# Two transformer layers for two batch elements per core: first loads reordered, output products issued in pieces, the closing operations rearranged, operation offsets replanned

**Profile.** One profiled execution on the slowest core, in us unless ns is written; L12 is line 12 of the kernel. 1 busy time (PEld: TensorE's weight loads), 2 busy tenths in 40 slices (PEclk: granted clock), 3 DMA queues, 4 the chain that ended last, 5 costly groups with the idle time before them and its releaser, 6 DMA issues.

```text
span 718.8 us, 15888 instructions; the slowest of 8 cores (710.9 to 718.8 us)
## 1 busy us (share of the span) xinstructions
PE 583.8 (81%) x6260; PEld 394.6 (55%) x6260; DVE 472.1 (66%) x1077; ACT 383.6 (53%) x1112; POOL 167.8 (23%) x231
## 2 busy tenths in 40 slices
PE   2879999987687789998889999767668898777766
PEld 2536776666344345776555777533457544456643
DVE  1467776766789855775655775789844468885542
ACT  0347777774221236784445875445674544778411
POOL 1121112100110744002534000255310134611200
PEclk9999999997699999999999999999989999889797
DMA  8900000000000000000000000020200002100000
GB/s 198 325 34 2 3 2 2 2 2 1 1 0 1 0 1 1 2 3 2 0 2 0 3 2 2 1 51 0 54 2 2 1 0 52 42 12 2 1 15 15
DMA packets 6071, 15.19 MB, mean 21 GB/s; under 512 B 941, under 2 KB 3373, under 8 KB 5486
## 3 DMA queue, kind: packets, MB, share of 16 engines
q1 hardware_dynamic: 5998, 14.18, 7.3%
HBM read 9.99 MB, written 0.52 MB: 15 GB/s over the span
## 4 chain that ended last, share of the span: by engine, by line
PE 61%; DVE 21%; ACT 10%; issue 5%; POOL 2%; DMA 2%; SPq 0%; DVEq 0%; ACTq 0%; POOLq 0%
PE ps L616 11%; PE ps L530 8%; PE ps L571 8%; ACT s_probs L885 5%; PE ps L672 5%; PE ps L647 4%; DVE s_turn L1192 4%; PE ps L686 3%; DVE s_turn L1232 3%; PE ps L705 3%; PE ps L584 3%; PE ps L772 2%; PE ps L603 2%; PE ps L781 2%; DMA s_x<-in_x_dram 2%
## 5 line engine op out<-in xcount | busy, mean ns | idle before, releaser
L885 ACT ACTIVATE s_probs<-ps,s_nm 128x256 f32<-128x256 f32 (+3 forms) x256 | 134.5, 533 | 40.4 <-DVE s_nm L1175 39.2
L1175 DVE TENSOR_REDUCE s_nm<-ps 128x1 f32<-128x256 f32 (+3 forms) x256 | 112.7, 481 | 43.2 <-PE ps L534 43.0
L616 PE MATMUL ps<-s_turn,s_v 128*32 128x128 f32 (+1 forms) x1280 | 91.2, 280 | 16.6 <-DVE s_turn L1192 15.4
L530 PE MATMUL ps<-s_k,s_q 64*128 64x512 f32 (+3 forms) x512 | 97.0, 470 | 2.6 <-ACT s_v L959 1.6
L1192 DVE COPY s_turn<-ps 128x512 f32<-128x512 f32 (+1 forms) x112 | 68.4, 611 | 45.2 <-PE ps L571 45.1
L571 PE MATMUL ps<-ident,s_probs 64*128 64x64 f32 x1536 | 73.4, 233 | 13.2 <-ACT s_probs L885 11.5
L616 PEld LDWEIGHTS ps<-s_turn,s_v 128*32 128x32 f32 (+1 forms) x1280 | 67.7, 124 | 28.9 <-ACT s_turn L905 17.6
L905 ACT COPY s_turn<-ps 128x512 f32<-128x512 f32 (+1 forms) x112 | 58.8, 525 | 44.4 <-PE ps L571 43.9
L571 PEld LDWEIGHTS ps<-ident,s_probs 64*128 64x128 f32 x1536 | 58.1, 141 | 38.4 <-issue 35.5
L1055 POOL TENSOR_TENSOR s_o<-s_turn 128x256 f32<-128x256 f32 x64 | 52.2, 838 | 65.1 <-DVE s_turn L1232 64.9
L1044 POOL COPY s_blank<-s_sums 128x512 f32<-128x512 f32 x32 | 19.9, 621 | 186.4 <-DVE s_sums L1140 186.4
(11 more groups left out here) (167 smaller groups left out, 999.2 us busy)
## 6 DMA issues: line engine op xcount, KB each, us to landing
s_o<-s_v SPq DMA_DIRECT2D x4, 512.0 KB, 4.5
w1qkv<-in_w1qkv_dram SPq DMA_DIRECT2D x1, 1536.0 KB, 10.2
wqkv<-in_wqkv_dram SPq DMA_DIRECT2D x1, 1536.0 KB, 14.7
s_o<-s_v SPq DMA_DIRECT2D x4, 384.0 KB, 5.6
s_o<-in_wmod_dram SPq DMA_DIRECT2D x2, 384.0 KB, 5.9
gw<-in_gw_dram SPq DMA_DIRECT2D x1, 682.0 KB, 17.5
s_k<-in_masks_dram SPq DMA_DIRECT2D x1, 544.0 KB, 12.3
s_x<-in_x_dram SPq DMA_DIRECT2D x2, 256.0 KB, 11.3
```

What stands on the lines that cost most here:

```text
L530: pe.matmul(st.bank(e)[:, at:at + n], st.q[half, to_q, qt * P:(qt + 1) * P], st.k[half, tile, 0:n], start=True, stop=False)
L616: ins = pe.matmul(st.bank(2)[rows:rows + A.out, qt * P:(qt + 1) * P], v, part, start=(kt == 0), stop=(kt == qt))
L885: ins = act.activation(st.probs[:, 2 * (k % 2) + e, at:at + width], st.bank(e)[:, at:at + width], ACT.Exp, bias=st.nm[:, col:col + 1], sca ...
L1175: ins = dve.tensor_reduce(st.nm[:, col:col + 1], st.bank(e)[:, at:at + n], AX.X, ALU.max, negate=True)
```

**Timings so far.**

| | before |
|---|---|
| time, median of 3 | 717.46 us (717.44 to 721.01) |
| the profiled execution's own time | 720.58 us |
| its span, slowest core (7) | 718.8 us |
| spans of the other cores | 710.9 to 713.9 us |
| TensorE busy | 583.8 us (81%) |
| VectorE busy | 472.1 us (66%) |
| ScalarE busy | 383.6 us (53%) |
| GpSimd busy | 167.8 us (23%) |
| mean granted TensorE clock, core 7 | 0.944 |
| chain that ended last | PE 61%, DVE 21%, ACT 10%, issue 5%, POOL 2%, DMA 2% |

**Computes.**

```python
# per batch element: x is 512 tokens x 128; c modulates every sublayer (adaLN)
# layer 0: differential attention, 8 heads (two causal softmaxes of 16 channels each, one subtracted)
attn = softmax(A1) - lam * softmax(A2);  O = attn @ V
O = O / sqrt(mean(O*O) + EPS) * rms_scale * (1 - LAMBDA_INIT);  y = O @ W_o
# layer 0 ffn: per block of 64 one hidden unit is picked (argmax of mask logits), relu, product
# layer 1: rotary causal attention, 16 heads of 64 channels
out = softmax(q k^T / 8 + causal) @ v;  y = out @ W_out
# layer 1 ffn: DEPTH = 2 local transformer layers
def _layer(x, ...):
    h = shift_token(x);  q, k, v = split(h @ wqkv)
    q, k = rotary_xpos(l2norm(q) * qs, l2norm(k) * ksc)
    x = x + local_attention(q, k, v) @ wo        # windows of 64, 8 heads of 64
    h = layernorm(shift_token(x)) * lg + lb
    a, g = split(h @ w1 + b1);  h = a * gelu(g)  # 341 hidden units, in chunks of 128, 128, 85
    return x + h @ w2 + b2
# each sublayer: x = x + gate * f(layernorm(x) * (1 + scale) + shift), gate and the rest from silu(c) @ Wmod
```

**Change tried.** The load of x for element 0 is issued second, after c; the modulation weights of layer 1 become a part of their own ("mod1"), issued after the masks, and their eight column products move from the head of the program to the end of the qkv0 stage of element 0. pe_pair_out goes pair by pair instead of token tile by token tile; in the second round of layer 1 and in both local rounds its first three pairs are issued inside the attention, into PSUM bank 0. The last product of the gated layer goes chunk by chunk, with a wait for each chunk. In the last layer x + gate * y is computed ahead, so that after the last product there are two VectorE operations instead of three. Offsets and the PACES table are new in many places.

```diff
         loads = {
-            "mod": [(cT[:, :, :], a["cT"]), (wmod[0], a["wmod"][0]), (wmod[1], a["wmod"][1])],
+            "c": [(cT[:, :, :], a["cT"])],
+            "mod": [(wmod[0], a["wmod"][0])],
+            "mod1": [(wmod[1], a["wmod"][1])],
...
-            issue(sp, "mod")
+            issue(sp, "c")
             sp.dma_start(streams[0].x[:, :, :], x_dram[0]).then_inc(streams[0].x_loaded.sem, 16)
-            for part in ("ident", "layer0", "masks", "rest0"):
+            for part in ("mod", "ident", "layer0", "masks", "mod1", "rest0"):
                 issue(sp, part)
...
-        def pe_pair_out(pe, st, A, r, wo, bank, at):
-            yield at
-            pe.wait_ge(st.o_read.sem, st.o_read.at(A.groups, r))
-            for qt in range(NT):
-                for f in range(A.pairs):
-                    ins = pe.matmul(st.bank(bank)[:, qt * P:(qt + 1) * P], st.oT[:, f, qt * P:(qt + 1) * P], wo[:, f, :], start=(f == 0), stop=(f == A.pairs - 1))
+        def pe_pair_out(pe, st, A, r, wo, bank, at, early):
+            last = len(A.cells) - 1
+            for f in range(A.pairs):
+                yield at if f == A.pairs - 1 else early[f]
+                if bank == 2:
+                    pe.wait_ge(st.o_read.sem, st.o_read.at(A.groups, r))
+                else:
+                    pe.wait_ge(st.exped.sem, st.exped.at(2 * last + 1, r))
+                    pe.wait_ge(st.x_read.sem, st.x_read.at(A.groups - 1, r))
+                    pe.wait_ge(st.o_read.sem, st.o_read.at(f + 1, r))
+                for qt in range(NT):
+                    ins = pe.matmul(st.bank(bank)[:, qt * P:(qt + 1) * P], st.oT[:, f, qt * P:(qt + 1) * P], wo[:, f, :], start=(f == 0 and qt == 0), stop=(f == A.pairs - 1 and qt == NT - 1))
             ins.then_inc(st.out.sem, 1)
...
+        def pe_mod_columns(pe, l):
+            for n, seg in enumerate((0, 1, 3, 4)):
+                ins = pe.matmul(ps[:, 6, (4 * l + n) * B:(4 * l + n + 1) * B], wmod[l][:, seg * D:(seg + 1) * D], cT[:, l, :], start=True, stop=True)
+            ins.then_inc(s_modc, 1)
...
-            yield pe_at + 6.3
-            pe.wait_ge(st.g_hid.sem, st.g_hid.at(NC, l))
-            for t in range(NT):
-                for c, m in enumerate(CH):
-                    ins = pe.matmul(st.bank(0)[:, t * P:(t + 1) * P], st.hid[0:m, c, t * P:(t + 1) * P], gw2[0:m, l, c, :], start=(c == 0), stop=(c == NC - 1))
+            for c, m in enumerate(CH):
+                yield pe_at + 4.66 + 0.9 * c
+                pe.wait_ge(st.g_hid.sem, st.g_hid.at(c + 1, l))
+                for t in range(NT):
+                    ins = pe.matmul(st.bank(0)[:, t * P:(t + 1) * P], st.hid[0:m, c, t * P:(t + 1) * P], gw2[0:m, l, c, :], start=(c == 0 and t == 0), stop=(c == NC - 1 and t == NT - 1))
             ins.then_inc(st.g_out.sem, 1)
...
+            if not st.s:
+                yield AT["qkv0"] + 3.8
+                wait_loaded(pe, "mod1")
+                pe_mod_columns(pe, 1)
...
-                yield from pe_pair_attention(pe, st, LOCAL, r, AT[f"att{r}"])
-                yield from pe_pair_out(pe, st, LOCAL, r, wow[:, l], 0, AT[f"tail{l}"])
+                done = AT[f"att{r}"] + LOCAL.back(len(LOCAL.cells) - 1)
+                yield from merged(pe_pair_attention(pe, st, LOCAL, r, AT[f"att{r}"]),
+                                  pe_pair_out(pe, st, LOCAL, r, wow[:, l], 0, AT[f"tail{l}"], [done - 1.20, done + 0.10, done + 0.20]))
...
+            if l == DEPTH - 1:
+                yield AT[f"gate{l}"] + 1.80
+                dve.wait_ge(st.h_ready.sem, st.h_ready.at(1, 4 + l))
+                dve.wait_ge(st.biased.sem, st.biased.at(1, 1 + l))
+                dve.tensor_tensor(st.tmp[:, :, :], st.y[:, :, :], modb[:, st.s, 3:4, :].to_broadcast([P, NT, D]), ALU.mult).then_inc(st.finished.sem, 1)
+                dve.wait_ge(st.finished.sem, st.finished.at(1))
+                dve.tensor_tensor(st.x[:, :, :], st.x[:, :, :], st.tmp[:, :, :], ALU.add).then_inc(st.finished.sem, 1)
...
-            yield AT[f"gate{l}"] + 9.2
+            yield AT[f"gate{l}"] + 9.68
             dve.wait_ge(st.g_out.sem, st.g_out.at(1, l))
-            dve.wait_ge(st.biased.sem, st.biased.at(1, 1 + l))
-            dve.tensor_tensor(st.y[:, :, :], st.y[:, :, :], st.tiles(0), ALU.add).then_inc(st.y_added.sem, 1)
+            if l < DEPTH - 1:
+                dve.wait_ge(st.biased.sem, st.biased.at(1, 1 + l))
+                dve.tensor_tensor(st.y[:, :, :], st.y[:, :, :], st.tiles(0), ALU.add).then_inc(st.y_added.sem, 1)
+                return
+            dve.wait_ge(st.finished.sem, st.finished.at(2))
+            dve.tensor_tensor(st.tmp[:, :, :], st.tiles(0), modb[:, st.s, 3:4, :].to_broadcast([P, NT, D]), ALU.mult).then_inc(st.finished.sem, 1)
+            dve.wait_ge(st.finished.sem, st.finished.at(3))
+            dve.tensor_tensor(st.tmp[:, :, :], st.x[:, :, :], st.tmp[:, :, :], ALU.add).then_inc(st.finished.sem, 1)
...
-            yield AT["end"]
-            dve.wait_ge(st.y_added.sem, st.y_added.at(2, DEPTH - 1))
-            dve.tensor_tensor(st.tmp[:, :, :], st.y[:, :, :], modb[:, st.s, 3:4, :].to_broadcast([P, NT, D]), ALU.mult).then_inc(st.finished.sem, 1)
-            dve.wait_ge(st.finished.sem, st.finished.at(1))
-            dve.tensor_tensor(st.tmp[:, :, :], st.x[:, :, :], st.tmp[:, :, :], ALU.add).then_inc(st.finished.sem, 1)
```

The replanned offsets, examples of some forty (the PACES rows of tail1 and norm5 are those of element 0, then tail1 of element 1):

```diff
     def mix(self, k):
-        return self.turn(k) + 1.65
+        return self.turn(k) + 1.99
...
-NARROW = Pace(6.2, (1.50, 2.20), (2.30, 4.20), 7.29, 6.20, 10.71)
+NARROW = Pace(6.2, (1.67, 2.20), (2.64, 4.20), 7.29, 6.20, 11.27)
...
-FFN0_PACE = 4.4
+FFN0_PACE = 4.17
...
-"end0", 11.4
+"end0", 13.98
...
-"tail1": (1.134, 1.46), "norm5": (1.0, 0.45)
+"tail1": (1.134, 1.28), "norm5": (1.27, 0.97)
...
-"tail1": (1.0, 1.46)
+"tail1": (0.00, 1.00)
```

More of the change, by code:

```diff
@@ L158, in back @@
         if self.final(c):
-            return self.mix(c) + (1.5 if self.per == 2 else 0.5)
+            return self.mix(c) + (1.42 if self.per == 2 else 0.5)
         return self.start(c) + self.pace.back
@@ L185, in __init__ @@
     def __init__(self, pace, normed):
-        self.v = [pace * j + 0.85 for j in range(NT)] if normed else [12.1, 13.7, 13.9, 15.0]
+        self.v = [pace * j + 0.59 for j in range(NT)] if normed else [12.1, 13.7, 13.9, 15.34]
         self.mm = [pace * u for u in range(8)]
-        self.prod = [t + 0.65 for t in self.mm]
+        self.prod = [t + 0.70 for t in self.mm]
         self.turn = [t + 3.85 for t in self.mm]
         if normed:
-            self.prod = [t + 1.3 for t in self.mm]
+            self.prod = [t + 1.20 for t in self.mm]
             self.root = self.prod[-1] + 2.1
-            self.norm = [self.root + 2.35 + 0.7 * j for j in range(NT)]
+            self.norm = [self.root + 2.35 + 0.70 * j for j in range(NT)]
             self.turn = [8.4 + 1.4 * j for j in range(NT)] + [t + 0.9 for t in self.norm]
-        self.ss = [t + 1.4 for t in self.prod]
-        self.rot = [t + 1.35 for t in self.prod]
+        self.ss = [t + 0.72 for t in self.prod]
+        self.rot = [t + 1.81 for t in self.prod]
         self.over = self.turn[-1] + 1.25
 PROJ1, PROJ_LOCAL = Projection(1.65, False), Projection(2.05, True)
-NORM, NORM_SHIFTED = (0.0, 1.3, 2.9, 3.8, 4.4, 5.2), (0.0, 1.9, 3.5, 6.1, 6.7, 7.5)
-FFN0_PACE = 4.4
+NORM, NORM_SHIFTED = (0.0, 1.01, 2.9, 3.8, 4.4, 5.2), (0.0, 1.9, 3.5, 6.1, 6.7, 7.5)
+FFN0_PACE = 4.17
 def stage_starts():
-    lengths = [("mod", 1.0), ("norm0", NORM[-1]), ("qkv0", 4.6), ("att0", PAIR0.over + 3.9), ("end0", 11.4), ("norm1", NORM[-1]),
+    lengths = [("mod", 1.0), ("norm0", NORM[-1]), ("qkv0", 4.6), ("att0", PAIR0.over + 4.02), ("end0", 13.98), ("norm1", NORM[-1]),
                ("ffn0", 2.0 + NT * FFN0_PACE + 5.0), ("norm2", NORM[-1])]
@@ L210, in stage_starts @@
         lengths += [(f"proj{1 + g}", PROJ1.over), (f"att{1 + g}", PAIR1.over + 0.5)]
-    lengths += [("rest", 6.7), ("norm3", NORM[-1] + 1.5)]
+    lengths += [("rest", 6.04), ("norm3", NORM[-1] + 1.5)]
     for l in range(DEPTH):
@@ L435, in __init__ @@
                 self.g_out = signal(n("g_out"), 1, 1)
-                self.finished = signal(n("finished"), 2)
+                self.finished = signal(n("finished"), 4)
             def bank(self, n):
@@ L563, in pe_pair_turn @@
                 pe.wait_ge(other.copied1.sem, other.copied1.at(cell + 1, round_))
+            else:
+                pe.wait_ge(s_modc, 3 + 2)
             turned_by.append((st, r, k))
@@ L761, in pe_local_tail @@
             pe_at = AT[f"gate{l}"]
-            yield AT[f"tail{l}"] + 3.8
+            yield AT[f"tail{l}"] + 4.19
             pe.wait_ge(st.y_added.sem, st.y_added.at(1, l))
@@ L800, in pe_stream @@
             for n in range(2):
-                yield AT["qkv0"] + 2.2 + 0.8 * n
+                yield AT["qkv0"] + 1.25 + 0.8 * n
                 if n == 0:
@@ L835, in pe_stream @@
             pe.wait_ge(st.v_ready.sem, st.v_ready.at(NT, 2))
```

(37 more changed lines are left out.)

17 lines of the change are left out of this document (9 added, 8 removed), and 16 rows, old and new, of the table PACES.

**Forecast.** The prediction took TensorE, busy 81% of the span, to bound the middle, and chains to bound both ends. Its terms: 717.5 - 3.5 (start) - 5 (element 1's tail) - 1.5 (closing) - 1.5 (early products) = 706 us, between 699.5 and 713.

**Outcome.** The kernel now needs 3.7% less time.

| | before | after |
|---|---|---|
| time, median | 718.48 us (4 runs, 717.44 to 721.01) | 691.60 us (4 runs, 690.59 to 693.68) |
| ratio after to before | | 0.9625, 95% interval 0.9589 to 0.9661 |
| the profiled execution's own time | 720.58 us | 693.68 us |
| its span, slowest core | 718.8 us (core 7) | 691.9 us (core 0) |
| spans of the other cores | 710.9 to 713.9 us | 683.7 to 690.0 us |

A forecast was written before the change was run, and what follows sets the result against it.

The forecast's parts named there:

- Start: Head of the kernel: x loaded earlier and half the modulation products off the path; hidden input some 4 us earlier, net 3.5 us.
- Element 1's tail: Element 1's last scaling to shift product: output product partly before the scaling, sum and shift earlier; 5 of some 10 us won.
- The closing: End of the kernel: final product starts before the last chunk, 0.8 us; one closing operation of 0.69 us goes; together 1.5 us.
- Early products at the other attention ends: Attention ends other than element 1's last: early products fill small gaps in a nearly full TensorE, 1.5 us.
- All other offsets: The rest of the new offsets across the kernel: counted as zero, plus or minus 3 us.
- The way to the other side: Some ten stage borders: waiting operations ahead of ready ones, 1 to 3 us each, give about 721 us; slower: 0.03.

**Why the prediction was right in direction and wrong in size.**

The measured outcome, 718.5 to 691.6 us, has two causes of about the same size. One is the new order in which the engines take the operations of the two elements: with the new offsets alone the kernel took 708.1 us, 10.1 less. The other is the new structure, earlier loads and products cut into pieces: alone it took 706.4 us, 11.9 less. Together they save 26.9 us, so 4.9 us need both. The work is the same (6260 matmul records, TensorE busy 583.8 and 582.5 us); its idle time fell by 25.6 us. Half of the gain lies at the end: the stretch from element 1's shift in the last local layer to the end fell from 117.1 to 104.0 us. The next largest, 6.7 us, lies in the first local layer.

- Start. The prediction counted 3.5 us, since x is loaded first and half of the modulation products leave the path: right in mechanism. Element 0's first hidden input is ready at 12.6 instead of 16.9 us, 4.3 us earlier. By element 1's normalization ahead of layer 1 the lead is 2.2 us (245.2 against 247.4). The rest is lost to the clock: layer 0 takes 206.2 us at a granted clock of 0.94 and some 209.3 at 0.925 in both kernels, but most cores of the changed kernel had the lower one, and seven of eight before had the higher. Why the clock was lower there isn't shown.
- Element 1's tail. The prediction saw some 10 us lost between element 1's last scaling and its shift product, and counted 5 as won: the mis-sized term. There were 12.3 us, now 3.2, so 9.1 us went. The step that failed is "Element 0's products must still run, so I count 5 as won". They must run, but element 1's normalization leaves TensorE without work for 6 us right behind the shift product, and element 0's gate products (5.3 us, 666.46 to 671.77) fit in there; only its last product reaches past that gap. Three entries of the plan alone brought the 12.3 us down to 5.4, and the kernel to 713.2 us, 5.1 less; the structure with the old offsets brought them to 8.7.
- The closing. The prediction counted 1.5 us: 0.8 because the last product can start before its last chunk is ready, 0.7 for one VectorE operation less. From element 1's last hidden input to the end 16.2 us became 14.7, so the sum came out, but by luck, since two errors nearly cancel. The last product now ends 1.45 us after its last chunk is ready instead of 3.0, which is 1.5 us and not 0.8. Against that, the last chunk is ready 1.0 us later (9.0 instead of 8.0), because element 0's last product now runs beside element 1's gate products. This holds although six records of the first gate product took 4.56 us at the lower clock before (from 702.87 us on core 7), where six take 2.74 us at the full one. With the new order and that product in one piece it is 10.6 us, and the whole stretch 18.8. With the product in one piece in the changed kernel it took 694.3 us, 2.7 more, with intervals that overlap; core by core at full clock it is 2.4 us, 0.9 from element 0's product in front and 1.5 from element 1's own.
- Early products at the other attention ends. The prediction counted 1.5 us: there it is about 0. With all early products late again the kernel took 693.2 us, 1.6 more, with overlapping intervals, and layer 1 and the first local layer took the same time within 1 us. Their use is in the last tail, where element 1 has nothing beside it: the scaling is followed by the shift product after 4.4 us instead of 3.2.
- All other offsets. "The rest of the new offsets I count as zero, plus or minus 3" is the second step that failed. The first local layer became 6.7 us shorter (100.4 to 93.7), and putting back only the offsets inside the attention cells lengthens it to 99.4 again. The two rounds of layer 1 became 4.8 us shorter; the lengths of the stages account for 2.4 of that, and the rest goes at least in part with the clock (0.98 before, 0.99 after). Putting back the offsets of the projections cost nothing. TensorE was idle for 135 us before, and the prediction priced the visible waits of the tail but none in the middle. Which of the moved operations in the attention cells carries how much was not taken apart.
- The way to the other side. The prediction named waiting operations put ahead of ready ones at the stage borders, which would eat all gains (721 us). A little of this exists: local layer 1 up to element 0's last hidden input took 80.0 us instead of 77.2, and at like granted clock it is some 3 us too (77.5 at 0.99 to 1.00 against 74.9 at 0.977), so it is the order, which holds element 0 back, and not the clock. The stretch after the first local layer took 18.1 us instead of 16.2, and this one goes mostly with the clock: it ran at 0.86 to 0.92, and with the old lengths of the stages it took 16.7 us at 1.00. Together they cost some 5 us and not 26.

The Trainium skill, "PSUM — Partial Sum Buffer", "Engine vs sequencer instructions", says that ScalarE's, VectorE's and GpSimd's queues are strict FIFO and that matmuls start and complete in program order. The traces agree: before, the sum of element 1, whose product had ended at 688.05, waited on VectorE until 691.33 behind element 0's three gate operations (688.95 to 691.41). The Trainium skill, "Perfetto Trace Analysis", "Optimization Strategy", says that a kernel with several regimes may gain by interleaving them; the 5.3 us of element 0's products under element 1's normalization are such a case here.

**What to carry to other kernels.**

When two independent streams share in-order engines, price a reordering by the idle time of the busiest engine that the moved work can fall into, not by a share of the wait that it removes: here a gap of 6 us took 5.3 us of products, and 9.1 of 12.3 us of waiting went. Reordering and cutting belong together: a product of 2.84 us that fitted no gap came to stand in front of the other stream's gate products, and a product that is cut can also start on its first chunks. A gain at the start is counted only as far as a later mark still shows it. And before a stretch is said to be longer or shorter by the order, compare cores of like granted clock.

**What the runs showed of the hardware that was not expected.**

TensorE's granted clock differs between the cores and between the orders, and hides part of the difference. In the changed kernel's profiled execution, in the stretch from 590 to 665 us (the windows view, whose last columns are granted clock, DMA share and GB/s), core 0 had a mean granted clock of 0.86 and core 3 one of 1.00:

```profile
590.00:665.00 75.00, 58.36 (x821) 43.08 (x820) 54.04 (x133) 50.25 (x169) 20.41 (x30) 0.86 0.07 17
```

```profile
590.00:665.00 75.00, 56.10 (x853) 42.33 (x852) 53.22 (x135) 53.18 (x170) 21.46 (x30) 1.00 0.06 14
```

Core 0 needed 80.5 us from the shift of local layer 1 to element 0's last hidden input, core 3 77.5 us, with the same program and data of the same size: 3.0 us, as much as the difference between some of the experiments. Clock levels are 1.2 and 2.4 GHz, so a mean of 0.86 is a stretch in which a bit over a quarter of the time was at the lower one. On the page of the changed kernel above, the clock falls in slices 10 to 13, 28 and 35 to 37, and in the slice before each of these falls TensorE was 80% busy or more, in the first slice of the fall 60 to 80%. Between the orders, the last stretch, from element 1's last hidden input to the end, ran at 0.80 to 0.82 before and at 0.98 to 1.00 after. This is why the experiments above are compared stretch by stretch and core by core, and a difference of 1 or 2 us in the whole time is not called shown.
